# Cross-attention and quantised FFN: 32x32 block turns on VectorE in place of turns on TensorE, clamps on ScalarE

**Trace summary.** One profiled execution on the slowest core, in us unless ns is written; L12 is line 12 of the kernel. 1 busy time (PEld: TensorE's weight loads), 2 busy tenths in 40 slices (PEclk: granted clock), 3 DMA queues, 4 the chain that ended last, 5 costly groups with the idle time before them and its releaser, 6 DMA issues.

```text
span 403.0 us, 10979 instructions
## 1 busy us (share of the span) xinstructions
PE 375.1 (93%) x3614; PEld 282.9 (70%) x3614; DVE 343.5 (85%) x614; ACT 277.8 (69%) x592; POOL 187.6 (47%) x330
## 2 busy tenths in 40 slices
PE   7789989999999999999999999999858999997895
PEld 3578878888888888888888888887644343333553
DVE  1898899989999888999889999888664799996996
ACT  2497667766677666777666777666764989965990
POOL 6543555455564454655455554413240666650333
PEclk9999999999999999999999999999999999999999
DMA  8800000110000100000100000000000000000344
GB/s 237 254 24 26 25 24 23 33 36 23 23 23 24 36 31 23 23 23 29 32 30 23 23 11 21 13 11 0 2 2 0 2 0 0 2 0 2 106 156 159
DMA packets 19753, 15.47 MB, mean 38 GB/s; under 512 B 2320, under 2 KB 19472, under 8 KB 19728
## 3 DMA queue, kind: packets, MB, share of 16 engines
q1 hardware_dynamic: 18624, 14.16, 11.5%
q10 hardware_dynamic: 1104, 0.99, 0.9%
HBM read 10.95 MB, written 4.19 MB: 38 GB/s over the span
## 4 chain that ended last, share of the span: by engine, by line
PE 67%; DVE 16%; ACT 7%; issue 5%; DMA 2%; SPq 1%; POOL 0%; DVEq 0%; ACTq 0%
PE ps_g L488 12%; PE ps_g L463 8%; PE ps_g L501 8%; PE ps_s L476 7%; PE ps_g L409 6%; PE ps_g L440 4%; PE ps_g L393 3%; PE ps_g L395 3%; PE ps_g L419 3%; PE ps_g L420 3%; DVE HMAX L1047 3%; PE ps_g L586 2%; DVE mx L874 2%; PE ps_g L451 2%; DMA X<-in_x 2%
## 5 line engine op out<-in xcount | busy, mean ns | idle before, releaser
L889 DVE SCALAR_TENSOR_TENSOR sp<-ps_s,mc 128x1024 f32<-128x1024 f32 x64 | 75.0, 1211 | 0.1
L874 DVE TENSOR_REDUCE mx<-ps_s 128x16 f32<-128x2048 f32 x32 | 72.6, 2267 | 0.2 <-DVE sigq L1000 0.2
L488 PE MATMUL ps_g<-consts_sb,sp 128*128 128x128 f32 x512 | 66.5, 273 | 2.1 <-DVE sp L889 2.1
L649 ACT ACTIVATE pT<-ps_g 128x512 f32<-128x512 f32 x64 | 34.7, 594 | 43.2 <-PE ps_g L488 43.2
L488 PEld LDWEIGHTS ps_g<-consts_sb,sp 128*128 128x128 f32 x512 | 58.7, 141 | 6.5 <-issue 3.5
L642 ACT ACTIVATE pT<-ps_g 128x512 f32<-128x512 f32 x64 | 34.7, 595 | 30.5 <-PE ps_g L488 30.5
L813 POOL TENSOR_TENSOR vareps<-mv,eps_sb 128x1 f32<-128x1 f32 x32 | 6.2, 195 | 93.3 <-DVE mv L966 93.3
L917 DVE TENSOR_SCALAR pT<-pT 128x512 f32<-128x512 f32 x64 | 31.2, 490 | 15.4 <-ACT pT L642 12.4
L853 POOL TENSOR_TENSOR Hb<-Hb,upc 128x512 f32<-128x512 f32 x23 | 29.9, 1311 | 29.6 <-ACT upc L761 29.6
L476 PE MATMUL ps_s<-km,qT 32*128 32x256 f32 x512 | 36.7, 400 | 0.5 <-ACT qT L677 0.3
L463 PE MATMUL ps_g<-wo,attnT 128*128 128x256 f32 x128 | 36.1, 405 | 0.7 <-ACT attnT L690 0.6
(11 more groups left out here) (138 smaller groups left out, 844.7 us busy)
## 6 DMA issues: line engine op xcount, KB each, us to landing
X<-in_x SPq DMA_DIRECT2D x32, 128.0 KB, 2.1
out<-y SPq DMA_DIRECT2D x16, 256.0 KB, 2.4
ctx<-in_ctxT SPq DMA_DIRECT2D x32, 64.0 KB, 1.8
ctx<-in_ctxT SPq DMA_DIRECT2D x32, 32.0 KB, 2.0
wd_f<-in_w_down SPq DMA_DIRECT2D x1, 704.0 KB, 5.6
wg_f<-in_w_gate SPq DMA_DIRECT2D x1, 640.0 KB, 6.6
wu_f<-in_w_up SPq DMA_DIRECT2D x1, 640.0 KB, 6.1
wk<-in_Wk ACTq DMA_DIRECT2D x1, 256.0 KB, 3.1
```

Of the source, the lines that this page charges most:

```text
L488: mm = eng.transpose(bank[:, j * P:(j + 1) * P], sp[:, w, j * P:(j + 1) * P], ident[:, :])
L649: eng.activation(pT[w][:, :], bank[:, :], ACT.Relu, scale=-1.0).then_inc(s["act_neg"], 1)
L874: eng.tensor_reduce(mx[:, :, :], ps_s[:, :, :].rearrange("p w (j t) -> p w j t", j=4), AX.X, ALU.max).then_inc(s["dve_max"], 1)
L889: eng.scalar_tensor_tensor(out=sp[:, ws, :].rearrange("p w (j t) -> p (w j) t", j=4), in0=ps_s[:, ws, :].rearrange("p w (j t) -> p (w j) t ...
```

**Timings so far.**

| what | before |
|---|---|
| median of three runs | 406.34 us (406.04 to 407.65) |
| the profiled execution | 404.85 us, its span 403.0 us |
| TensorE matmul busy | 375.1 us (93%) |
| VectorE busy | 343.5 us (85%) |
| ScalarE busy | 277.8 us (69%) |
| GpSimd busy | 187.6 us (47%) |
| chain that ended last | PE 67%, DVE 16%, ACT 7% |
| TensorE clock granted | 9 of 10 or more in every slice of the page |

**Task.**

```python
def xattn(query, key_value):                       # query = layernorm(x)
    q, k, v = (query @ Wq + bq), (key_value @ Wk + bk), (key_value @ Wv + bv)   # in 16 heads of 16
    attn = clip(einsum('bhqd,bhkd->bhqk', q, k) * 16 ** -0.5, -10000, 10000)
    attn = softmax(attn, axis=-1)
    return einsum('bhqk,bhkd->bqhd', attn, v).reshape(B, Nq, C) @ Wo + bo
def ffn(x):                                        # x = layernorm(...)
    xq = act_fake_quant(x, clip_x)                 # one scale: sigmoid(clip) * max(abs(x)) / 127
    h = silu(xq @ quant(w_gate).T) * (xq @ quant(w_up).T)      # weights: one scale a row
    return act_fake_quant(h, clip_down) @ quant(w_down).T
x = x + xattn(layernorm(x), ctx)
x = x + ffn(layernorm(x))
```

**Change tried.** VectorE's 32x32 block transpose takes the place of both of TensorE's turns and of both of ScalarE's copies behind the value products; the products are written into the bank in another order of columns, and the rows of `Wo` are loaded in the order that block turns leave. Both upper clamps become Relu of the negative on ScalarE, and exponentials take two tiles at a time. The weight scales and other steps on the feed-forward weights move to other steps, and loads are issued in another order.

```diff
+                wait(eng, s["act_exp"], m.count(2, 2))
+                strips = BANK_A[:, :].rearrange("p (k n v t) -> p k v n t", k=2, n=4, v=2)
...
+                        mm = eng.matmul(strips[32 * j:32 * j + 32, w // 2, w % 2], vaug[m.par][:, head(w, j), :],
+                                        pT[:, w, j * P:(j + 1) * P].rearrange("p (n t) -> p n t", n=4),
+                                        start=True, stop=True)
...
             def step(b):
                 scores(b)
-                turn_back(b)
                 turn_scores(b, b - 1, 2, "T2", "B")
                 turn_scores(b, b - 1, 3, "T3", "C")
...
-                turn_heads(b)
+                weigh(b)
                 turn_rows(b)
-                weigh(b)
...
                 negatives(m, 2, BANK_B)
                 negatives(m, 3, BANK_C)
+                exps(m, 1)
...
-                exps(b, 0, BANK_C)
-                exps(b, 1, BANK_D)
+                negatives(b, 0, BANK_C)
+                negatives(b, 1, BANK_D)
+                exps(b, 0)
...
+                    ws = slice(2 * half, 2 * half + 2)
+                    wait(eng, s["act_neg"], b.count(4, 2 * half + 2))
+                    eng.activation(pT[:, ws, :], pT[:, ws, :], ACT.Exp, scale=-1.0).then_inc(s["act_exp"], 1)
...
-            def upper_clamp(b, w):
-                if b.there():
-                    wait(eng, s["act_exp"], b.count(4, w + 1))
-                    eng.tensor_scalar(pT[w][:, :], pT[w][:, :], 1.0, 0.0, ALU.min, ALU.max) \
-                       .then_inc(s["dve_min"], 1)
+            def turn_heads(b):
+                m = b - 1
+                if not m.there():
+                    return
+                wait(eng, s["pe_pv"], m.count())
+                eng.transpose(o32[:, :, :].rearrange("p h r -> p (h r)"), BANK_A[:, :]).then_inc(s["dve_o"], 1)
+                wait(eng, s["dve_o"], m.count())
+                eng.reciprocal(rc[:, :], o32[:, :, D]).then_inc(s["dve_rc"], 1)
+                wait(eng, s["dve_rc"], m.count())
+                inv = rc[:, :].rearrange("p (h o) -> p h o", o=1).broadcast_to([P, H, D])
+                eng.tensor_tensor(attn[:, :, :], o32[:, :, 0:D], inv, ALU.mult).then_inc(s["dve_attn"], 1)
+                wait(eng, s["dve_attn"], m.count())
+                wait(eng, s["pe_wo"], (m - 1).count())
+                eng.transpose(attnT[:, :, :].rearrange("p k t -> p (k t)"),
+                              attn[:, :, :].rearrange("p h d -> p (h d)")).then_inc(s["dve_at"], 1)
...
-                if b.i is None and b.c == B + 1:
+                if b.i is None and b.c == B:
                     eng.wait_ge(s["wd_in"], 32)
                     weight_scale(2, wd_f[:, :, :])
...
+                turn_heads(b)
...
-                if b.i is None and b.c == -1:
+                if b.i is None and b.c == 1:
                     eng.wait_ge(s["wg_in"], 48)
                     weight_scale(0, wg_f[:, :, :])
-                if b.i is None and b.c == 0:
+                if b.i is None and b.c == 2:
                     eng.wait_ge(s["wu_in"], 48)
                     weight_scale(1, wu_f[:, :, :])
-                if b.i is None and b.c in (1, 2):
-                    whole_weights(b.c - 1)
+                if b.i is None and b.c in (3, LAST + 1):
+                    whole_weights(0 if b.c == 3 else 1)
```

More of the change, by code:

```diff
@@ L158, in xattn_ffn @@
             "consts_in vectors_in wk_in wq_in wv_in wo_in ctx0_in ctx1_in x0_in x1_in wg_in wu_in wd_in out0_done out1_done "
-            "pe_s pe_t pe_pv pe_k pe_xt pe_v pe_ot pe_q pe_at pe_wo "
-            "dve_init dve_max dve_m dve_sub dve_min dve_rc dve_attn dve_x1 dve_st1 dve_st2 dve_mv1 dve_mv2 "
+            "pe_s pe_t pe_pv pe_k pe_xt pe_v pe_q pe_wo "
+            "dve_init dve_max dve_m dve_sub dve_o dve_rc dve_attn dve_at dve_x1 dve_st1 dve_st2 dve_mv1 dve_mv2 "
             "dve_zmax dve_small dve_w dve_wscale dve_wq dve_part dve_scales dve_xc dve_h dve_hs dve_hmax dve_h16 "
             "dve_hq dve_y dve_xqT dve_res "
-            "act_exp act_neg act_o act_km act_xt act_v act_at act_q act_misc act_w16 act_wT act_xr act_silu act_silu5 "
+            "act_exp act_neg act_km act_xt act_v act_q act_misc act_w16 act_wT act_xr act_silu act_silu5 "
             "act_up act_h1 "
@@ L196, in xattn_ffn @@
             sp = sba("sp", [P, 4, 512])
-            pT = [sba(f"pT{w}", [P, 512]) for w in range(4)]
-            oT = sba("oT", [P, 4, P])
+            pT = sba("pT", [P, 4, 512])
+            o32 = sba("o32", [P, H, 32])
             rc = sba("rc", [P, H])
@@ L309, in load_wo @@
             def load_wo():
-                rows = Wo.rearrange("(c k w p) n -> c w p k n", c=2, k=2, w=2)
+                rows = Wo.rearrange("(c k v e d) n -> c e v d k n", c=2, k=2, v=2, e=2)
                 for c in range(2):
-                    for w in range(2):
-                        at = 64 * w + 32 * c
-                        eng.dma_start(wo[at:at + 32, :, :], rows[c, w]).then_inc(s["wo_in"], 16)
+                    for e in range(2):
+                        for v in range(2):
+                            at = 64 * c + 32 * e + 16 * v
+                            eng.dma_start(wo[at:at + 16, :, :], rows[c, e, v]).then_inc(s["wo_in"], 16)
             def load_ctx(b):
@@ L336, in _ @@
             load_x(Ix(1))
+            load_ctx(Ix(1))
+            load_x(Ix(2))
             gate_or_up_load(eng, w_gate, wg_f, "wg_in")
-            load_x(Ix(2))
-            load_ctx(Ix(1))
             load_x(Ix(3))
@@ L367, in _ @@
             eng.wait_ge(s["consts_in"], 16)
-            eng.wait_ge(s["wk_in"], 16)
+            eng.wait_ge(s["wk_in"], 32)
             eng.wait_ge(s["dve_init"], 3)
@@ L417, in project_values @@
                 if b.i is None and b.c == 0:
-                    eng.wait_ge(s["wv_in"], 16)
+                    eng.wait_ge(s["wv_in"], 32)
                 eng.matmul(BANK_C[:, 0:C], ctx[b.par][:, 0, :], wv[:, 0, :], start=True, stop=False)
@@ L426, in turn_rows @@
                     return
-                tenant(b, "AT", "D")
+                tenant(b, "XT", "D")
                 wait(eng, s["pool_xh"], n.count())
@@ L431, in turn_rows @@
                 mm.then_inc(s["pe_xt"], 1)
[L433 to L452, removed]
             def project_out(b):
@@ L459, in project_out @@
                 if m.i is None and m.c == 0:
-                    eng.wait_ge(s["wo_in"], 64)
-                wait(eng, s["act_at"], m.count())
+                    eng.wait_ge(s["wo_in"], 128)
+                wait(eng, s["dve_at"], m.count())
                 for k in range(KC):
@@ L496, in weigh @@
                 wait(eng, s["act_v"], m.count())
-                wait(eng, s["dve_min"], m.count(2, 2))
-                wait(eng, s["act_exp"], m.count(4, 4))
+                wait(eng, s["act_exp"], m.count(2, 2))
+                strips = BANK_A[:, :].rearrange("p (k n v t) -> p k v n t", k=2, n=4, v=2)
                 for w in range(4):
                     for j in range(4):
-                        mm = eng.matmul(BANK_A[32 * j:32 * j + 32, w * P:(w + 1) * P], vaug[m.par][:, head(w, j), :],
-                                        pT[w][:, j * P:(j + 1) * P], start=True, stop=True)
+                        mm = eng.matmul(strips[32 * j:32 * j + 32, w // 2, w % 2], vaug[m.par][:, head(w, j), :],
+                                        pT[:, w, j * P:(j + 1) * P].rearrange("p (n t) -> p n t", n=4),
+                                        start=True, stop=True)
                 mm.then_inc(s["pe_pv"], 1)
@@ L544, in step @@
                 if b.i is None and b.c == 0:
-                    keep_busy(BANK_A, ones[:, :], wq[:, :, :].rearrange("p k c -> p (k c)"), 2)
+                    keep_busy(BANK_A, ones[:, :], wq[:, :, :].rearrange("p k c -> p (k c)"), 1)
                 turn_scores(b, b, 0, "T0", "C")
@@ L556, in _ @@
             eng.wait_ge(s["act_wT"], len(WEIGHT_CHUNKS))
-            keep_busy_between(BANK_A, 8)
+            keep_busy_between(BANK_A, 4)
             spread_max(eng, 0)
@@ L627, in _ @@
             for dst, src, landed in ((consts_sb[:, :], consts, "consts_in"),
-                                     (wk[:, :, :], Wk.rearrange("(k p) n -> p k n", p=P), "wk_in"),
+                                     (wk[:, 0, :], Wk[0:P, :], "wk_in"),
+                                     (wk[0:CK2 + 1, 1, :], Wk[P:CK + 1, :], "wk_in"),
                                      (vectors_sb[:, :], vectors, "vectors_in"),
-                                     (wq[:, :, :], Wq.rearrange("(k p) n -> p k n", p=P), "wq_in"),
-                                     (wv[:, :, :], Wv.rearrange("(k p) n -> p k n", p=P), "wv_in")):
+                                     (wq[:, :, :], Wq.rearrange("(k p) n -> p k n", p=P), "wq_in")):
                 eng.dma_start(dst, src).then_inc(s[landed], 16)
             eng.wait_ge(s["vectors_in"], 16)
```

(62 more changed lines are left out.)

**Outcome.** Run time went down by 3.1%.

The kernel after takes 394.06 us (median of 4 runs, 392.97 to 395.26), beside 406.66 us for the kernel before; the ratio is 0.969 (95% interval 0.965 to 0.973). It is faster by 12.6 us, and the forecast was 388 us, 379 to 401.

The account below looks back on a forecast made before the run. The prediction took TensorE as the limit before and VectorE after, at about 8.05 us a step: 406.3 - 16.6 (0.52 us in each of 32 steps) - 2 (ends of the phase) = 387.7 us; predicted 388, range 379 to 401.

Parts of the forecast that it names:

- TensorE the limit before, VectorE after: Middle of the first phase: TensorE, busy 50.00 of 50 us, set the 8.57 us step; afterwards VectorE sets it.
- the 7.77 us that it left to TensorE: First phase: the step if TensorE stayed the limit, with turns of 0.58 and 0.22 us out of its chain.
- VectorE's step of 8.05 us: First phase: VectorE's busy time near 7.7 us plus 0.3 to 0.4 us, saving 0.52 us in each of 32 steps.
- the 18.6 us forecast: Whole kernel: predicted gain, 16.6 us from 32 shorter steps plus 2 us for the ends of the phase.
- The allowance of 0.3 to 0.4 us: VectorE's step: lost overlap and short waits because turn, reciprocal, division and turn now depend on one another.
- 2 us from the ends of the phase: Ends of first phase: 2 us gained, weight scales no longer delaying the first row maximum, last scale a step earlier.
- The fear of a turn at half speed: VectorE's block turns at half speed: 0.94 us more, step 9.0 us, time about 418 us; chance of slower 0.09.

**Why the forecast held, and where its gain was too large.**

**The main cause of the 12.6 us.** TensorE set the pace of the attention phase and lost 0.8 us of turns a step; VectorE took them over, became the limit itself, and let 0.28 us a step through (8.58 to 8.30 us). From the row maximum of batch 4 to that of batch 31 the traced execution is 8.3 us shorter (231.3 to 223.0 us), out of 9.5 us between the two traces; the other 3.1 us between the medians lie in how executions vary. The two halves of the change need each other. With the clamps alone moved to ScalarE the kernel took 406.2 us, no change, since TensorE stayed full. With the turns alone moved it took 415.1 us against 406.5 for the kernel before, since VectorE then had turns and clamps.

**TensorE the limit before, VectorE after: right.** The forecast took VectorE's step for the new limit because its sum came out above the 7.77 us that it left to TensorE. In the kernel after VectorE waits for no other engine between 100 and 250 us, and one block turn more on VectorE made the step longer by the turn's own 0.63 us. Once VectorE's step was shortened, by other work between its dependent instructions and the first turn in place in PSUM, TensorE was full, at 7.94 us a step and not 7.77.

**VectorE's step of 8.05 us: 0.25 us too short**, 8.30 measured; over 32 steps this is the main term that made the gain smaller than the 18.6 us forecast. The forecast took the clamps off VectorE's busy time at their mean duration, added the turns at the durations of other instructions, and allowed 0.3 to 0.4 us for lost overlap and waits between turn, reciprocal, division and turn. What was wrong with that shows in the timeline (start us, us; in brackets the idle time before and what ended it), first with the clamps of the kernel before, then with the row of turns after:

```profile
219.07 0.43 DVE L917 TENSOR_SCALAR pT<-pT 128x512 f32<-128x512 f32 x1 [0.28 <-ACT pT L642]
219.42 0.42 DVE L972 BATCH_NORM_STATS2 stats<-X 128x6 f32 x1
219.96 0.43 DVE L917 TENSOR_SCALAR pT<-pT 128x512 f32<-128x512 f32 x1
220.31 0.17 DVE L977 BATCH_NORM_AGGREGATE mv<-stats 128x2 f32<-128x6 f32 x1
```
```profile
218.91 0.70 DVE L886 STREAM_TRANSPOSE o<-ps_g 128x512 f32<-128x512 f32 x1
219.66 0.25 DVE L888 RECIPROCAL rc<-o 128x16 f32<-128x16 f32 x1
219.94 0.52 DVE L891 TENSOR_TENSOR attn<-o,rc 128x256 f32<-128x256 f32 x1
220.58 0.45 DVE L894 STREAM_TRANSPOSE attnT<-attn 128x256 f32<-128x256 f32 x1
220.99 0.42 DVE L930 TENSOR_TENSOR X<-ps_g,X 128x256 f32 x1
```

In these lines an independent instruction starts 0.08 us before the one ahead ends; a dependent one starts 0.03 us or more after. So each instruction is counted here from its start to its own end or the start of the next, whichever comes first, in the whole steps between 50 and 250 us.

- The two clamps were priced at 528 ns each, 1.05 us together. They held 0.85 us of VectorE's step: each overlaps its successor, and their mean in these steps is 508 ns. Even that is a stretched mean. Of 46 clamps 34 lasted 0.43 us and 12 lasted 0.63 to 0.84 us, all 12 behind a GpSimd subtraction that was running when they started. Put back into the kernel after, where none ran beside one, they lasted 0.41 us and cost 0.65 us a step.
- The two turns were priced at 528 and 413 ns, 0.94 us; they took 705 and 446 ns, 1.15 us.
- The division was taken over unchanged at 413 ns. It now reads the turned tile in SBUF and took 504 ns. With the tile turned in place in PSUM it took 424 ns.
- The allowance of 0.3 to 0.4 us was a little large: lost overlap came to 0.16 us and gaps to 0.15 us, and 0.06 us came back where the second turn overlaps its successor. Other work between the four, with the tile in PSUM, took at least 0.32 us off the step.

The misses on the clamps (0.20 us), the turns (0.21) and the division (0.08), less 0.10 on the allowance, come to some 0.4 us. The rest of VectorE's step got 0.12 us cheaper by its new order: statistics and the clamp of the row maximum less, aggregates and shifts more. That leaves the 0.25 us, within rounding.

**2 us from the ends of the phase: not shown.** The forecast added them because the weight scales no longer hold up the first row maximum and the last scale starts a step earlier. The start was 1.2 us shorter in the traced execution. Two kernels with the same first phase had their row maximum of batch 4 at 47.5 and 48.8 us (the kernel after 48.0, before 49.2), so that gain is 0.4 to 1.7 us, and its cause stays open: putting back the old steps of the weight scales, or the old order of loads, left it in place. The kernel before had its second row maximum at 23.2 us and the kernel after at 19.9 us, but the weight scales, moved behind it, took 2.1 us ahead of each of the next two, and by batch 4 the lead was 1.2 us again.

The ending to the largest row entry got 2.2 us shorter, which was not taken apart, and the 2.2 us were lost again at once. In the kernel after, TensorE has less to do in the last steps, and its granted clock is at the lower of its two levels, 1.2 GHz, for part of the ending and of the hand-over to the feed-forward stage (a mean of 0.66 of full speed from 290 to 300 us). The eight filling matmuls ahead of the first quantised rows, which only keep TensorE busy, then took 3.39 us in place of 1.90. The four runs of the kernel after agree with it: 393.0 and 393.2 us at a mean granted clock of 0.988 and 0.989, 394.9 and 395.3 us at 0.983. In the kernel with the other order and the turn in PSUM, filling two idle stretches of TensorE of 2.3 us held the clock at 1.00 from 260 to 295 us, and the time fell from 384.8 to 381.8 us; the filling was not tried in the kernel after itself.

**The fear of a turn at half speed: not borne out.** Had block turns run at half the speed assumed, the two would have taken 1.88 us and the kernel about 418; they took 1.15. The Trainium skill (Vector Engine (DVE) Microarchitecture Reference, 3.8 The reshape front-end and per-opcode configuration) says that the block transpose is pipelined to one element per cycle per lane. The trace agrees in kind: a turn of 512 columns out of PSUM and one of 256 out of SBUF took 705 and 446 ns, 1.0 ns for each column more, though their sources differ.

**What to carry to other kernels.**

When work goes from the engine that sets the pace to one that is 91% busy, the gain is the distance to the second engine's new step, not the work taken away; price what is taken off that engine, and what is added, from start to start in the timeline and not by a row's mean duration: two clamps of 528 ns held 0.85 us of a step, and 0.65 us where no GpSimd work ran beside them. Set independent work between instructions that need each other, and look at what each of them reads: here order and a turn in place in PSUM, with no instruction fewer, took another 9.2 us off (394.1 to 384.8 us), and filling two idle stretches of the ending another 3.1.

**What the runs showed of the hardware.**

- A VectorE division with its large input in SBUF depends on what GpSimd does at that moment. In the kernel after it took 0.42 us in the 6 batches with no GpSimd work beside it and 0.50 us in the mean of the 26 others. With other work set between turn, reciprocal and division it met GpSimd's work at another point and took 854 ns, and one division that started together with a GpSimd addition of 0.73 us took 1.02 us. When it read PSUM it took 412 to 424 ns, with GpSimd's work beside it or not. The Trainium skill (SBUF — State Buffer, Who interferes with whom) says that a VectorE instruction with two SBUF inputs and a GpSimd instruction that reads SBUF lock each other out. The trace agrees, with those 1.02 us; and moving the residual sum into a gap ahead of the division, so that the two started together, left the kernel no faster (395.9 us against 394.1), with a step 0.17 us longer.
- Which of the two engines lost time went by which started first. In the kernel before, the upper clamp on VectorE and a GpSimd subtraction, both reading and writing SBUF, ran side by side once a step. In 12 of 23 steps the subtraction had started 0.06 to 0.26 us ahead: it took 0.61 us, and the clamp 0.63 to 0.84. In the other 11 the two started within 0.03 us of each other: the clamp took 0.43 us, and the subtraction 0.86 to 0.90. One step of each kind:

```profile
210.33 0.61 POOL L816 TENSOR_TENSOR xh<-X,mv 128x256 f32<-128x256 f32 x1
210.50 0.73 DVE L917 TENSOR_SCALAR pT<-pT 128x512 f32<-128x512 f32 x1 [0.39 <-ACT pT L642]
...
219.07 0.90 POOL L816 TENSOR_TENSOR xh<-X,mv 128x256 f32<-128x256 f32 x1
219.07 0.43 DVE L917 TENSOR_SCALAR pT<-pT 128x512 f32<-128x512 f32 x1 [0.28 <-ACT pT L642]
```

- VectorE's 32x32 transpose worked in place on one PSUM bank of 128x512 fp32, in 721 ns, where from PSUM to SBUF it took 705.
